# Full attention as a query-major pass for the maximum and a key-major pass that carries it as a 25th row

**Profiler page.** The page is one execution under the profiler, slowest core; times in us unless marked ns, Lnnn a source line. Parts: engine busy times, 40 slices in busy tenths (PEclk is TensorE's granted clock), DMA queues, the critical chain, the costliest instruction groups (busy, mean ns, idle before and its releaser), DMA issues.

```text
span 405.9 us, 9802 instructions; the slowest of 8 cores (402.3 to 405.9 us)
## 1 busy us (share of the span) xinstructions
PE 319.8 (79%) x4102; PEld 265.0 (65%) x4102; DVE 237.8 (59%) x632; ACT 157.1 (39%) x380; POOL 37.4 (9%) x37
## 2 busy tenths in 40 slices
PE   0938788399999999897772999888786559997866
PEld 0626677389999988785561777676565356775655
DVE  4294455246544556464343888889256637986536
ACT  2513332014433334344120466656464202545660
POOL 7070000009620400000000000000000000000000
PEclk9977996779999999997896699999999588999998
DMA  7700027660503100001202000000000186000000
GB/s 165 274 1 2 1 62 163 166 157 2 107 2 87 21 2 2 2 2 27 54 0 63 18 3 2 2 2 4 2 0 2 38 155 119 2 3 2 0 2 27
DMA packets 19146, 17.66 MB, mean 44 GB/s; under 512 B 1184, under 2 KB 18080, under 8 KB 18464
## 3 DMA queue, kind: packets, MB, share of 16 engines
q1 hardware_dynamic: 19104, 17.05, 17.5%
HBM read 12.59 MB, written 4.46 MB: 42 GB/s over the span
## 4 chain that ended last, share of the span: by engine, by line
PE 58%; DVE 13%; ACT 13%; DMA 9%; issue 5%; SPq 1%; DVEq 0%; ACTq 0%
PE SB L830 9%; PE MB L932 8%; PE SB L852 7%; PE SB L801 6%; ACT PT L1070 4%; PE SB L813 4%; ACT sq L1141 3%; DMA QH<-q_scratch 3%; DVE MX L1230 2%; DMA PT<-packed_dram 2%; PE TB L842 2%; DMA QO<-slots_q 2%; PE SB L738 2%; PE SB L932 2%; PE TB L730 2%
## 5 line engine op out<-in xcount | busy, mean ns | idle before, releaser
L1070 ACT ACTIVATE PT<-SB 128x512 f32<-128x512 f32 x156 | 84.9, 595 | 109.5 <-PE SB L852 109.3
L1230 DVE TENSOR_REDUCE MX<-SB 128x128 bf16<-128x512 f32 (+3 forms) x122 | 100.1, 824 | 23.7 <-PE SB L801 12.4
L1238 DVE TENSOR_REDUCE NM<-TB 128x2 bf16<-128x256 bf16 (+2 forms) x83 | 38.7, 466 | 34.5 <-PE TB L842 34.2
L852 PE MATMUL SB<-negident_b,NM 128*128 128x256 bf16 (+1 forms) x372 | 50.7, 265 | 8.7 <-DVE NM L1238 8.7
L830 PE MATMUL SB<-QH,W 128*128 128x128 f32 x320 | 49.1, 292 | 0.0
L801 PE MATMUL SB<-QO,KO 128*128 128x128 bf16 x368 | 35.4, 232 | 17.3 <-DMA KO<-slots_k 7.7
L801 PEld LDWEIGHTS SB<-QO,KO 128*128 128x128 bf16 x368 | 23.8, 103 | 30.1 <-issue 17.3
L852 PEld LDWEIGHTS SB<-negident_b,NM 128*128 128x128 bf16 x372 | 31.5, 100 | 16.0 <-DVE NM L1238 11.2
L830 PEld LDWEIGHTS SB<-QH,W 128*128 128x128 f32 x320 | 41.6, 196 | 0.0
L730 PE MATMUL TB<-ident_b 128*128 128x128 bf16 x550 | 37.1, 229 | 4.6 <-ACT rs L1085 4.6
L730 PEld LDWEIGHTS TB<-ident_b 128*128 128x128 bf16 x550 | 35.0, 104 | 6.4 <-ACT rs L1085 5.4
(11 more groups left out here) (211 smaller groups left out, 390.5 us busy)
## 6 DMA issues: line engine op xcount, KB each, us to landing
QH<-q_scratch SPq DMA_DIRECT2D x4, 1024.0 KB, 8.5
W<-packed_dram SPq DMA_DIRECT2D x1, 1874.0 KB, 15.6
PT<-packed_dram SPq DMA_DIRECT2D x1, 968.5 KB, 8.4
W<-packed_dram SPq DMA_DIRECT2D x1, 932.0 KB, 11.0
slots_k<-K SPq DMA_DIRECT2D x4, 192.0 KB, 4.5
slots_q<-Q SPq DMA_DIRECT2D x4, 192.0 KB, 3.0
KP<-slots_k SPq DMA_DIRECT2D x4, 192.0 KB
QP<-slots_q SPq DMA_DIRECT2D x4, 192.0 KB
```

Source lines behind the costliest of these rows:

```text
L852: ins = pe.matmul(dst, NM[:, r, i:i + 1].broadcast_to([P, P]), negident_b[:, :].unsqueeze(1).broadcast_to([P, reps, P]), start=False, stop ...
L1070: act.activation(probs(a, 2 * it + hg)[:, t, h0:h0 + nh, i0:i0 + ni], slots(a, r)[:, t, :, :], ACT.Exp, scale=8.0 ** -0.5).then_inc(draine ...
L1230: ins = dve.tensor_reduce(dst, src, AX.X, ALU.max)
L1238: dve.tensor_reduce(NM[:, r, 0:q], TB[:, 0:P * q].rearrange("p (q j) -> p q j", q=q), AX.X, ALU.max).then_inc(rowmax_ready, 1)
```

**Starting point.**

| what | value |
| --- | --- |
| time, median of 3 runs | 409.92 us (409.18 to 409.99) |
| profiled execution, its own time | 407.97 us |
| its span, slowest core (402.3 to 405.9 us over the cores) | 405.9 us |
| PE busy | 319.8 us (79%) |
| DVE busy | 237.8 us (59%) |
| ACT busy | 157.1 us (39%) |
| POOL busy | 37.4 us (9%) |
| chain that ended last, by engine | PE 58%, DVE 13%, ACT 13%, DMA 9%, issue 5% |
| row maximum behind the transposes (L1238), mean of one | 466 ns, x83 |
| transposes of the column maxima (L842), mean of one | 225 ns, x196 |

**Reference program.**

```python
x = x + causal_attention(ln(x))                    # one head of 128
x = x + ffn(ln(x)); x = x + positional_attention(ln(x)); x = x + ffn(ln(x))
# full attention, 16 heads of 4 features, 512 x 512 scores each
left = x[..., :64]
q = (left @ Wq.T).reshape(N, S, 16, 4)
k = (left @ Wk.T).reshape(N, S, 16, 4)
v = (left @ Wv.T).reshape(N, S, 16, 4)
energy = einsum('nqhd,nkhd->nqkh', q, k)
att = softmax(energy / 8 ** 0.5, axis=2)
out = einsum('nqkh,nkhd->nqhd', att, v).reshape(N, S, 64) @ Wo.T + bo
x = x + out
x = x + adapters(ln(x))                            # choose 1 of 8 by reconstruction loss
x = x + window_attention(ln(x)); x = x + adapters(ln(x))
```

**Patch.** The full attention no longer uses `QO`, `KO` and the copies through memory. Per group of four heads, one-hot weights (`selq`, `selk`, held as bf16 pairs in the packed constants) place the parts in strips of 32 rows, one strip a head: 24 rows of slots, and row 24 for the maximum, which is 1 in the keys. There are 3 matmuls, one a part, for each of four groups, q and k, and each half of the tokens; ScalarE copies the keys' strips and VectorE the queries'. A portion is now four heads and 128 queries. `top` makes the scores of one head with queries on the partitions and 512 keys in the row, one matmul; `peak` takes the maximum of the row into a column of `PEAK`. `lead` adds the turned, negated maxima to the queries' strips in PSUM, `lift` copies the sum to bf16, and `raise` makes the scores a second time, keys on the partitions, with the maximum already taken off; `exps` is the exponential. The transposes, second maxima and lowering matmuls of the full attention go. Units go through banks 0 to 2 for `top` and 3 to 5 for `raise`. The window attention now uses `QP` and `KP`, and loads each half of the heads with a DMA of its own. `mid` and `low` are split in one event for q and one for k, for all attentions.

```diff
@@ -90,10 +91,18 @@
+TOP_BANKS, RAISE_BANKS = (0, 1, 2), (3, 4, 5)
+LIFTS = 3
+BF16_ONE = 0x3F80
 TILES = [hi - lo for lo, hi in PARTS]
-STEPS_DVE = {"rstd": 1, "newton": 1, "a_out": 1, "renorm": 1, "bias": 1, "total": 1, "select": 1, "mid": 1}
+STEPS_DVE = {"rstd": 1, "newton": 1, "a_out": 1, "renorm": 1, "bias": 1, "total": 1, "select": 1}
 NEWTON, PICKS, RELCLIP, TERN_STEPS = 2, 5, 8, 8
...
@@ -166,11 +175,18 @@
     ks, qs = ([(f"spread_{what}", a, p, part) for part in range(3)] for what in "kq")
     q_out = [("q_out", p)] if a == POS else []
+    mids, lows = ([(kind, a, p, what) for what in "kq"] for kind in ("mid", "low"))
+    if a == FULL:
+        strips = {what: [("strip", what, g, p) for g in range(PACKS)] for what in "kq"}
+        if p < NP - 1:
+            return [("proj_k", a, p), ("proj_q", a, p), *mids, *lows, ("proj_v", a, p), *strips["k"], *strips["q"]]
+        return [("proj_k", a, p), ("proj_q", a, p), mids[0], lows[0], mids[1], lows[1], *strips["k"], ("proj_v", a, p), *strips["q"]]
     if p == NP - 1 and a != WINDOW:
-        return [("proj_k", a, p), ks[0], ("proj_q", a, p), ("mid", a, p), ks[1], ("low", a, p), ks[2], ("proj_v", a, p),
+        return [("proj_k", a, p), ks[0], ("proj_q", a, p), *mids, ks[1], *lows, ks[2], ("proj_v", a, p),
...
+def two_passes(order, lo, hi, events):
+    units = [(it, g) for it in range(NT) for g in range(PACKS)]
+    due = {}
+    total, at, slot = sum(lag(e) for e in events[1:]), 0, 0
+    for m, e in enumerate(events):
+        at += lag(e) if m else 0
+        slot = max(slot, int(4 * lo + 4 * (hi - lo) * at / max(total, 1)))
+        due.setdefault(slot, []).append(e)
+    def top(m):
+        if m < PACKS * len(units):
+            order.add("top", *units[m // PACKS], m % PACKS, bank=TOP_BANKS[m % len(TOP_BANKS)], counts=())
+    def lift(k):
+        if 0 <= k < len(units):
+            order.add("lead", *units[k])
+            order.add("lift", *units[k])
+    def raised(k, j):
+        if 0 <= k < len(units):
+            order.add("raise", *units[k], j, bank=RAISE_BANKS[(PACKS * k + j) % len(RAISE_BANKS)])
+            order.add("exps", *units[k], j)
+    def weigh(k):
+        if 0 <= k < len(units):
+            it, g = units[k]
+            order.add("weigh", FULL, 2 * it + g // 2, (g % 2,))
+    def renorm(k):
+        if 0 <= k < len(units) and units[k][1] % 2:
+            order.add("renorm", FULL, 2 * units[k][0] + units[k][1] // 2)
+    for m in range(3):
+        top(m)
+    for k in range(max(len(units) + 3, max(due) // 4 + 1)):
+        if k == len(units) + 1:
+            order.free = (MB_BANK, *TOP_BANKS)
+        lift(k - 1)
+        for j in range(PACKS):
+            if j == 3:
+                weigh(k - 2)
+            top(PACKS * k + j + 3)
+            if k < len(units):
+                order.add("peak", *units[k], j)
+            raised(k - 1, j)
+            if j == 0:
+                renorm(k - 3)
+            order.some(due.get(4 * k + j, []))
 def attention(order, a, light, rest=()):
     units = units_of(a)
...
     per = len(units) // NT
     order.free = (MB_BANK,)
     cut = len(light[0]) - HELD[a]
-    pipeline(order, units, [(PARTS[0][1] * per + 5, PARTS[1][1] * per + 2, light[0][:cut])] + list(rest))
+    if a == FULL:
+        two_passes(order, PARTS[0][1] * PACKS + 4, PARTS[1][1] * PACKS + 1, light[0][:cut])
+    else:
+        pipeline(order, units, [(PARTS[0][1] * per + 5, PARTS[1][1] * per + 2, light[0][:cut])] + list(rest))
     order.free = ALL_BANKS
     order.some(kept_warm(stagger(0.7, light[1], light[0][cut:])))
...
@@ -467,7 +537,10 @@
         QP, KP = sb("QP", [P, H, T], BF16), sb("KP", [P, H // 2, T], BF16)
-        QO, KO = sb("QO", [P, H, T], BF16), sb("KO", [P, H, T], BF16)
+        QS, KS = sb("QS", [P, PACKS, T], BF16), sb("KS", [P, PACKS, T], BF16)
+        PEAK = sb("PEAK", [P, 2, P], BF16)
+        LIFT = sb("LIFT", [P, LIFTS, P], BF16)
         VO = [sb(f"VO{a}", [P, NT, H, VC]) for a in range(3)]
...
@@ -489,7 +562,9 @@
         ch = sb("ch", [P, 6, NA])
         SB = ctx.enter_context(nc.psum_tensor("SB", [P, RING, 2 * BANK], F32))
-        TB = ctx.enter_context(nc.psum_tensor("TB", [P, 2 * BANK], BF16))
+        TF = ctx.enter_context(nc.psum_tensor("TB", [P, BANK], F32))
+        TB = TF[:, :].bitcast(BF16)
+        LEAD = TF[:, BANK // 2:BANK].rearrange("p (n i) -> p n i", n=2)
         MB = ctx.enter_context(nc.psum_tensor("MB", [P, BANK], F32))
...
             if p == 0:
                 engine.wait_ge(prep_pool, 1 if a == POS else 2)
-            engine.wait_ge(spread[what, p], 16 * 3 * (a + 1))
-            dst = (KP, KO, KO)[a] if what == "k" else (QP, QO, QO)[a]
+            engine.wait_ge(spread[what, p], 16 * 3 * (1 if a == POS else 2))
+            dst = KP if what == "k" else QP
             nh = H // halves_in(a)
             for u in range(halves_in(a)):
...
@@ -798,7 +878,7 @@
                         h0 = HPG * hg + nh * q
                         for h in range(nh):
-                            ins = pe.matmul(sc[:, s, h, :], KO[:, h0 + h, P * jt:P * jt + P], QO[:, h0 + h, P * it:P * it + P],
+                            ins = pe.matmul(sc[:, s, h, :], KP[:, (h0 + h) % HPG, P * jt:P * jt + P], QP[:, h0 + h, P * it:P * it + P],
                                             start=not begun, stop=False, skip_group_check=True)
@@ -867,6 +947,46 @@
                         ins = lower(bank[:, :, P * i:P * i + P], i, BANK // n)
                     ins.then_inc(scores_shifted, 1)
+            def strip(ev, what, g, p):
+                take(ev)
+                pe.wait_ge(w_late, 16)
+                pe.wait_ge(low_ready, ev.last("low", FULL, p, what).c["low"])
+                src = Q3 if what == "q" else K3
+                rows = slice(STRIP * g, STRIP * g + STRIP)
+                for part in range(3):
+                    ins = pe.matmul(M(ev)[:, 0:width(p)], SEL3[what][rows, part, :], src[rows, part, cols(p)],
+                                    start=part == 0, stop=part == 2)
+                ins.then_inc(filled, 1)
+            def top(ev, it, g, j):
+                take(ev)
+                if j == 0:
+                    for part in range(NP):
+                        pe.wait_ge(*read(ev.last("strip", "k", g, part)))
+                    pe.wait_ge(*read(ev.last("strip", "q", g, part_of(it))))
+                rows = slice(STRIP * j, STRIP * j + STRIP)
+                pe.matmul(M(ev), QS[rows, g, P * it:P * it + P], KS[rows, g, :], start=True, stop=True).then_inc(topped, 1)
+            def lead(ev, it, g):
+                n = ev.c["lead"] - 1
+                pe.wait_ge(*read(ev.last("top", it, g, PACKS - 1)))
+                if n > 1:
+                    pe.wait_ge(lifted, n - 1)
+                pe.matmul(LEAD[:, n % 2, :], PEAK[:, n % 2, :], negident_b[:, :], start=True, stop=False)
+                pe.matmul(LEAD[:, n % 2, :], ident_b[:, :], QS[:, g, P * it:P * it + P], start=False, stop=True).then_inc(led, 1)
+            def raise_(ev, it, g, j):
+                take(ev)
+                n = ev.last("lead", it, g).c["lead"]
+                pe.wait_ge(lifted, n)
+                rows = slice(STRIP * j, STRIP * j + STRIP)
+                for s in range(NT):
+                    ins = pe.matmul(M(ev)[:, P * s:P * s + P], KS[rows, g, P * s:P * s + P], LIFT[rows, n % LIFTS, :],
+                                    start=s == 0, stop=s == NT - 1, skip_group_check=True)
+                ins.then_inc(raised, 1)
...
@@ -922,7 +1042,10 @@
                 take(ev)
                 it, hg = g // 2, g % 2
-                pe.wait_ge(*read(ev.last("shift", a, it, hg, QUARTERS[a] - 1 if a == POS else (sets[-1] + 1) * QUARTERS[a] // 2 - 1)))
+                if a == FULL:
+                    pe.wait_ge(*read(ev.last("raise", it, 2 * hg + sets[-1], PACKS - 1)))
+                else:
+                    pe.wait_ge(*read(ev.last("shift", a, it, hg, QUARTERS[a] - 1 if a == POS else (sets[-1] + 1) * QUARTERS[a] // 2 - 1)))
                 pe.wait_ge(*read(ev.last("proj_v", a, NP - 1 if a != WINDOW else part_of(it))))
                 pe.wait_ge(prep_pool, 1 if a == POS else 2)
...
@@ -1070,6 +1193,22 @@
                     act.activation(probs(a, 2 * it + hg)[:, t, h0:h0 + nh, i0:i0 + ni], slots(a, r)[:, t, :, :], ACT.Exp,
                                    scale=8.0 ** -0.5).then_inc(drained[2 * r + half], 1)
+            def exps(ev, it, g, j):
+                e = ev.last("raise", it, g, j)
+                h0 = PACKS * (g % 2)
+                act.wait_ge(raised, e.c["raise"])
+                act.activation(probs(FULL, 2 * it + g // 2)[:, 0:NT, h0 + j, :], M(e).rearrange("p (t i) -> p t i", t=NT),
+                               ACT.Exp, scale=8.0 ** -0.5).then_inc(drained[e.bank], 1)
+            def strip(ev, what, g, p):
+                if what == "k":
+                    copy_out(ev, KS[:, g, cols(p)], M(ev)[:, 0:width(p)], ACT.Identity, bias=w("keyone"))
```

(85 more changed lines are left out.)

**Forecast.** The full attention was taken as one loop through three engines, 16 portions going from 3.88 to 3.6 us. Gains of 4.5, 2.5 (start) and 0.5 (overlap), less 2.5 (positional), made about -5: 405.0 us, range 397.5 to 412.0.

**Effect.** The edit cost 7.6% of the run time.

The changed kernel takes 440.89 us (439.5 to 441.84, 4 runs) against 409.96 us: the ratio is 1.076, with an interval of 1.072 to 1.079. It is 31 us slower. The profiled execution spans 438.7 us on its slowest core, where the kernel before spanned 405.9 us, and all eight cores show the same: their mean clock is 0.820 to 0.834, where it was 0.911 to 0.927.

The account below looks back on a forecast made before the run.

Parts of the forecast that it names:

- The stage would run at full clock: Full attention: TensorE's work per portion falls from 3.5 to about 3.1 us; portion 3.6 instead of 3.88, 4.5 us gained.
- The closing chain would leave 0.5 us idle: End of each full-attention portion: last peak, lead matmuls, copy, first raised strip leave TensorE some 0.5 us idle.
- the four transposes taken away: Full attention, each portion: TensorE loses four transposes, about 0.4 us.
- The positional stage would lose 2.5 us: Positional stage: the first half's 24 strip matmuls enter nearly full TensorE time and wait for one spare bank; 2.5 us lost.
- The start of the stage would gain 2.5 us: Full attention's start: one-hot matmuls and copies replace a 7.73 us wait for slot copies; first scores about 2.5 us earlier.
- The window stage within 1 us: Window stage: its placing in two halves is worth nothing to within 1 us.
- Another 0.5 us for better overlap of peaks with raises: Full attention: 0.5 us gained because peaks and raises overlap better.
- The strongest way to the other side, 413.4 us,: Full attention: closing chain paid in full, portion 4.1 us; stage loses 3.5, positional 2.5, start gives 2.5. Slower overall: 0.18.

**Why the prediction was wrong.**

The prediction was 405.0 us, in a range of 397.5 to 412.0; the kernel took 440.9, against 410.0 before. What it said, point by point:

- **The stage would run at full clock (the step that failed).** TensorE's work for a portion of four heads and 128 queries was summed at full speed: 3.1 us, and 3.6 us for the portion. The granted clock was 0.50, 1.2 GHz, through nearly all of the 99 us of the full attention, where the kernel before had 1.00 in its own full attention between 230 and 261 us, and a portion took 5.9 us (two of them 11.8, from peak to peak in the chain) instead of 3.88. This is the main cause. It comes of the rows that the score matmuls read. With both score passes reading all 128 rows (which leaves out the separation of the four heads and keeps every instruction, wait and column), and the renorm, the step that divides by the sums of the exponentials, moved forward in both kernels compared, the clock went from 0.50 in most windows to 1.00 from 238 us on, and the time from 435.2 to 418.6 us: 16.7 us. Without the renorm moved the same edit gave 11.3 us (about 10 when each time is held against the kernel before as timed beside it). Both are probably low as a price of the clock, since full-height matmuls no longer run side by side. The kernel before, with nothing changed but its scores read from 32 rows instead of 128, the others being zeros, reached 1.00 between 11.5 and 23.8 us after its first score on the eight cores, where it had needed 3.7 to 8.6; on one core it stayed at 0.50 for 12 us in which TensorE was busy 11.95. The Trainium skill, in "TensorE: Matmul & The Clock Gate", Part 1, says that the throttled state is the default and that activity releases it, by how busy TensorE has been recently. By busy time alone the changed kernel, busy 27.93 of 31 us, would have run at full clock; the measurement decides, and it says that a busy TensorE can be one that the gate doesn't release. Whether it is the 32 rows themselves or the alternation of 32-row and full-height matmuls is not separated, since every kernel here with 32-row scores also has full-height matmuls between them.
- **The closing chain would leave 0.5 us idle.** (The chain closes each portion: last peak, lead matmuls, ScalarE's copy, first raise.) This term was too small, and a second one was left out. In the kernel with all rows and the renorm forward, at full clock, a portion without a renorm took 3.77 us: TensorE was busy 2.99 of them and idle 0.78, where 3.1 and 0.5 were forecast. A portion with a renorm took 4.83 us: busy 3.65, idle 1.18. Two portions together took 8.6 us, 4.3 each and not 3.6, so the stage would have missed its forecast at full clock too: it took 75.2 us in this kernel, where the kernel before took 65.8. (Of the terms of the 3.1, the four transposes taken away were put at 0.4 us; the kernel before spent 4.4 us on them in 8 portions, 0.55 each, which changes little.) In the changed kernel the renorm, every second portion, held VectorE for about 4 us behind TensorE transposes that lay behind a raise waiting for the lift. With the renorm ahead of the lead, and strips of 32 rows, the kernel took 435.2 us instead of 440.9; with all rows, 418.6 instead of 429.6. The two edits give more together than singly (11.3 + 5.7 = 17.0 against 22.3). The reason shows in the clock: with all rows and the renorm in its old place it fell to 0.50 three times between 250 and 286 us, each time behind 2 us in which TensorE was busy only 0.61 to 0.87, and with the renorm moved it didn't fall in that stretch. That the idle time made the dips is likely, not shown: one such stretch was followed by none.
- **The positional stage would lose 2.5 us.** The direction was right, the term too small: it ended 7.1 us later. The price was taken as the own time of the 24 strip matmuls, the one-hot ones that fill the strips for the first 256 tokens. With these held back until all banks of PSUM were free, the last weighing came 5.4 us earlier and the kernel took 437.9 us. Of these 5.4 us, 2.99 were TensorE's busy time for the 21 strip matmuls that had lain ahead of that weighing, near the 2.5 forecast; the other 2.4 are about what they waited for ScalarE, one strip behind the other (0.57, 0.40 and 1.00 us in three waits). The remaining 1.7 of the 7.1 us are not explained.
- **The start of the stage would gain 2.5 us.** It gained 2.9: the copies through memory are gone, and the one-hot matmuls and their copies take less.
- **The window stage within 1 us.** This missed too. It began 3.1 us sooner after the full attention: its last load took 5.45 us in the chain and not 7.26 (1.8 us), and the steps ahead of that load 38.6 us and not 39.9 (1.3 us). From its first score to the end of the kernel another 1.3 us went. No run takes this apart; that the loads in two halves did it was not tried.
- **Another 0.5 us for better overlap of peaks with raises.** No run shows it: between 230 and 261 us VectorE was busy 16.28 us, where it had been busy 26.48.
- **The strongest way to the other side, 413.4 us,** was the closing chain paid in full at full clock, 4.1 us a portion. It is near what was measured with the clock brought back (418.6, 4.3 us a portion) and far from the 440.9: no case of the prediction let the clock fall.

The reasoning erred by taking the clock as given. The row on which it rested, 1.00 between 230 and 261 us, belonged to a stage whose matmuls all used 128 rows, and the change took just that away.

**What to carry to other kernels.**

When a change cuts the rows that the stage's matmuls use, its TensorE work has to be priced at half clock as a rival, and the granted clock be read first in the new trace. Reading rows that hold zeros adds no column, and in the kernel before it kept the clock. An event that one engine runs in order and another feeds should be put where the feeding engine has nothing waiting ahead of it: at full clock a portion with the renorm took 4.83 us and one without 3.77. Extra work in a stage with one spare bank costs its waits as well as its own time: here about 2.4 us beside 3.0.

**What the runs showed of the hardware that was not expected.**

- TensorE at 0.50 to 0.53 of its clock over 99 us, on all eight cores, while busy 85.24 us of them on the slowest; and at 1.00 with 3.77 to 5.22 busy of each 6 us once the score matmuls read 128 rows and the renorm was moved. With strips of 32 the clock rose to 1.00 behind 80 full-height transposes and was at 0.50 again from 274 us on.
- A 32-row top and a 32-row raise of another strip do run side by side. In the kernel after (timeline of core 3):

```profile
245.08 0.60 PE L969 MATMUL SB<-KS,QS 32*128 32x512 bf16 x1 [1.13 <-DVE PEAK L1460]
...
245.18 0.58 PE L986 MATMUL SB<-LIFT,KS 32*128 32x128 bf16 x4
...
245.68 0.60 PE L969 MATMUL SB<-KS,QS 32*128 32x512 bf16 x1
```

  The second begins 0.10 us after the first and ends 0.08 us after it. The Trainium skill, in "TensorE: Matmul & The Clock Gate", Part 3, says that matmuls on different row groups run concurrently in the array; the trace agrees. What was won so was less than what the clock took: with the renorm moved in both, the strips took 435.2 us and all rows 418.6. With the raise alone at full height each pass began 0.53 us or more behind the other at the same clock, and the kernel took 450.2 us (one run), longer than with both on 32 rows (440.9) or both on 128 (429.6).
